# Routing pieces of a transformer kernel moved to other slots of the attention

**Profiler page.** One profiled execution on the slowest core, in us unless ns is written; L12 is line 12 of the kernel. 1 busy time (PEld: TensorE's weight loads), 2 busy tenths in 40 slices (PEclk: granted clock), 3 DMA queues, 4 the chain that ended last, 5 costly groups with the idle time before them and its releaser, 6 DMA issues.

```text
span 1089.9 us, 20994 instructions
## 1 busy us (share of the span) xinstructions
PE 892.0 (82%) x6059; PEld 714.4 (66%) x6059; DVE 797.5 (73%) x3228; ACT 678.1 (62%) x1923; POOL 597.1 (55%) x669
## 2 busy tenths in 40 slices
PE   3231259999979999999999999999999615999991
PEld 3121147777757888888778887787877514777771
DVE  6888738888847666667776677767777766888883
ACT  7221147777756877777777777677776304777771
POOL 1256625666665444454456754576756751666554
PEclk9655569999989999999999999999999856999996
DMA  9914726777645000000004000000000002777764
GB/s 325 353 43 143 286 77 228 239 243 261 206 142 192 2 2 2 2 2 2 1 2 170 17 12 2 2 16 17 11 2 17 26 30 75 239 238 245 265 220 145
DMA packets 58593, 122.67 MB, mean 113 GB/s; under 512 B 8296, under 2 KB 33264, under 8 KB 51568
## 3 DMA queue, kind: packets, MB, share of 16 engines
q1 hardware_dynamic: 47760, 100.38, 27.0%
q0 software_dynamic: 9984, 20.73, 5.6%
q10 hardware_dynamic: 736, 0.22, 0.1%
HBM read 77.67 MB, written 43.63 MB: 111 GB/s over the span
## 4 chain that ended last, share of the span: by engine, by line
PE 69%; DVE 14%; POOL 7%; issue 6%; ACT 2%; DMA 1%; POOLq 0%; DVEq 0%; SPq 0%; ACTq 0%
PE pair L791 9%; PE pair L809 9%; PE pair L843 7%; PE pair L820 7%; PE pair L731 4%; PE pair L732 4%; PE pair L733 4%; PE pair L700 3%; PE pair L702 3%; PE pair L701 3%; PE pair L711 3%; PE pair L712 3%; PE pair L719 3%; POOL pair_out L526 2%; POOL lists L518 2%
## 5 line engine op out<-in xcount | busy, mean ns | idle before, releaser
L573 POOL TENSOR_TENSOR big<-big,row_rec 128x256 f32<-128x256 f32 (+1 forms) x256 | 206.4, 828 | 224.0 <-DVE row_rec L1630 223.6
L1035 ACT ACTIVATE big<-xg_mem,neg_max 128x128 f32<-128x128 f32 (+1 forms) x512 | 226.8, 444 | 138.0 <-DVE neg_max L1571 138.0
L526 POOL DMA_INDIRECT pair_out<-yout_mem,row_i x184 | 189.5, 1030 | 154.7 <-DVE yout_mem L1499 111.0
L1571 DVE CUSTOM_DVE_ANT_0 xg_mem<-pair,later 128x128 f32<-128x128 f32 (+1 forms) x512 | 152.4, 354 | 82.5 <-PE pair L791 82.5
L518 POOL DMA_INDIRECT lists<-rec,pos_i x128 | 129.9, 1015 | 96.0 <-DVE pos_i L1256 61.7
L954 ACT ACTIVATE big<-pair,bias_at 128x512 f32<-128x512 f32 x184 | 126.8, 689 | 72.4 <-PE pair L702 68.4
L1480 DVE TENSOR_TENSOR ring_lo<-big,ring_hi 128x512 fp32r<-128x512 f32 x184 | 127.5, 694 | 53.1 <-ACT ring_hi L959 42.9
L791 PE MATMUL pair<-xg_mem 64*128 64x256 f32 (+1 forms) x1024 | 119.0, 351 | 0.5 <-DVE neg_max L1571 0.5
L791 PEld LDWEIGHTS pair<-xg_mem 64*128 64x128 f32 x1024 | 88.7, 187 | 39.8 <-issue 31.9
L843 PE MATMUL pair<-ident,big 128*128 128x128 f32 x768 | 106.6, 276 | 2.4 <-POOL big L573 2.3
L1035 ACT ACTIVATION_READ_ACCUMULATOR big<-xg_mem,neg_max 128x1 f32 x512 | 95.6, 187 | 0.0
(11 more groups left out here) (268 smaller groups left out, 2006.5 us busy)
## 6 DMA issues: line engine op xcount, KB each, us to landing
wring_mem<-wrec SPq DMA_DIRECT2D x46, 1024.0 KB, 6.9
lists<-empty SPq DMA_DIRECT2D x46, 264.0 KB, 5.1
xg_mem<-lists SPq DMA_DIRECT2D x46, 264.0 KB, 2.8
stage_mem<-pair_out SPq DMA_DIRECT2D x14, 512.0 KB, 7.5
wrec<-wring_mem SPq DMA_DIRECT2D x4, 1024.0 KB, 10.1
wrec<-att_w SPq DMA_DIRECT2D x4, 1024.0 KB, 11.1
pair_out<-yout_mem,row_i POOLq DMA_INDIRECT x184
x_tok<-in_x SPq DMA_DIRECT2D x4, 512.0 KB, 11.0
```

The source lines that it names most:

```text
L526: G.indirect_dma_start(pair_out[:, :], to, yout[n % 2][:, q, :], None).then_inc(y_stored[n % 2], 16)
L573: last = G.tensor_tensor(p_sb[k][:, :, cols], p_sb[k][:, :, cols], r, ALU.mult)
L1035: last = A(p_sb[k][:, j, cols], s_sb[k][:, j, cols], ACT.Exp, bias=neg_max[:, k, j, t:t + 1], scale=-1.0, accum_out=row_sum[:, k, j, t:t + 1])
L1571: last = V.tensor_tensor_reduce(s_sb[k][:, j, cols], s_bank[j][:, cols], later[:, cols], 1.0, 3e38, ALU.add, ALU.min, accum_out=neg_max[:, ...
```

**Timings so far.**

- time, median of 3: 1092.83 us
- profiled execution: 1091.99 us, span 1089.9 us
- PE busy (matmul): 892.0 us, 82%
- DVE busy (VectorE): 797.5 us, 73%
- ACT busy (ScalarE): 678.1 us, 62%
- POOL busy (GpSimd): 597.1 us, 55%
- chain that ended last: PE 69%, DVE 14%, POOL 7%, issue 6%

**Task.**

```python
# x: 16 sequences x 256 tokens x 128, f32
def ffn(x):                                   # mixture of 8 experts, 2 for each token
    x_hyper = project_to_ball(x @ Wp + bp)
    # hyperbolic distance of x_hyper to the 8 centroids:
    arg  = 1 + 2 * max(|x|^2 + |c|^2 - 2 x.c, 0) / ((1 - |x|^2) * (1 - |c|^2) + EPS)
    top_v, top_i = top_k(-arccosh(arg), 2)
    comb = one_hot(top_i) weighted by softmax(top_v)
    h = gelu(x @ W1[e] + b1[e])               # 128 -> 512, exact gelu
    return sum over e of comb[e] * (h @ W2[e] + b2[e])

def attn(x):                                  # 16 heads of 64, causal
    latent = x @ w_kv_down;  k, v = split(latent @ w_kv_up);  q = x @ w_q
    return softmax(mask(q @ k.T * 64**-0.5)) @ v @ w_out

x = x + 0.5 * ffn(layernorm(x))               # first expert layer
x = x + attn(layernorm(x))
x = x + 0.5 * ffn(layernorm(x))               # second expert layer, same weights
```

**Change tried.** Seven of the nine `PIECE_AT` offsets of the first three groups are others (the first and the sixth stay); the five places become six, since `carry`, until now in one piece with `pair_rows`, is a place of its own, and they lie at 14, 14, 16, 17, 18, 19 where they lay at 14, 15, 16, 20, 21. For the smaller groups carry stays in the slot of the pair rows. `first_owners(1)` follows the last place of the first group, so that it goes from slot 59 to 57. The scatters of the rows (`ROWS_AT`) stay where they are. Besides, the blocks that must be stored before a group of results is fetched are counted from the end of the routing group that holds the group's last tile: for the second layer the five counts are 11, 15, 21, 21, 23 where they were 11, 15, 19, 21, 23 by the tiles' own ends.

```diff
-        GROUP_BLOCKS = [[(TOP * P * (t0 + m) - E) // BLOCK + E for t0, m in gs] for gs in BACK_GROUPS]
+        def begun(f, tile):
+            end = min(t0 + m for t0, m in TOKEN_GROUPS[f] if t0 + m >= tile)
+            return (TOP * P * end - E) // BLOCK + E
+
+        GROUP_BLOCKS = [[begun(f, t0 + m) for t0, m in gs] for f, gs in enumerate(BACK_GROUPS)]
...
-        PIECES, PLACES = 9, 5
-        PIECE_AT = 3 * [[0, 4, 5, 6, 7, 8, 11, 12, 15]] + [[0, 1, 1, 2, 3, 4, 4, 5, 5], [0, 1, 1, 1, 2, 2, 2, 2, 2]]
-        PLACE_AT = 3 * [[14, 15, 16, 20, 21]] + [[6, 6, 7, 7, 8], [3, 3, 4, 5, 6]]
+        PIECES, PLACES = 9, 6
+        PIECE_AT = 3 * [[0, 1, 2, 3, 6, 8, 9, 10, 11]] + [[0, 1, 1, 2, 3, 4, 4, 5, 5], [0, 1, 1, 1, 2, 2, 2, 2, 2]]
+        PLACE_AT = 3 * [[14, 14, 16, 17, 18, 19]] + [[6, 6, 7, 7, 8, 8], [3, 3, 4, 5, 6, 6]]
...
                 if p == 4:
                     pair_rows(GROUPS + g, m)
+                if p == 5:
                     carry(g)
```

**Forecast.** TensorE was taken to set the pace in the attention, pausing for VectorE's copy. Of 8 us of pauses in three groups, 2 us would remain, so 6 us gained: 1086.8 us, range 1085.0 to 1090.0.

**Effect.** New time over old: 0.9957, so close to no change.

The changed kernel takes 1087.96 us (median of 5 runs) against 1093.11 us before: 5.15 us less, a ratio of 0.9957 with a 95% interval of 0.9942 to 0.9971. The profiled execution took 1089.94 us, the longest of its five (the others lie between 1087.82 and 1088.12 us), so the two traces differ by only 2.0 us in span (1089.9 and 1087.9 us).

A forecast was written before the change was run, and what follows sets the result against it.

The forecast's parts named there:

- TensorE sets the pace and loses time where it waits for VectorE's copy of the turned probabilities: Attention: TensorE runs almost without pause, losing time mainly at the product with the values; 12.4 us in 18 pauses.
- The size of the pauses open to the change, 8 us: First three attention groups: 2.7 us of TensorE pauses each, mainly behind offsets 15, 20 and 21; 8 us in all.
- Weights, pair rows and carry fit into the slots with the values and the sum into x: Longer attention slots: VectorE has 1.5 us to spare against an estimated 1.7, 1.2 and 1.4 us of small instructions.
- removes no work, it spreads it: Attention slots: the change moves small work to other slots without reducing it; 6 us gained.
- a remainder of 0.6 us of pause a group: First three attention groups: TensorE pause expected to stay after the change, 2 us in all.
- TensorE's pauses aren't made up later, so the gain reaches the end whole.: From the attention to the kernel's end: pauses saved on TensorE shorten the whole time by the full 6 us.
- Splitting carry off: Attention: carry, up to 8 small VectorE instructions (1.4 us), leaves offset 21, followed by a 1.19 us pause in group two.
- The later third fetch costs nothing: Second expert stage: the later fetch's sums, two of 0.69 us per half, fit VectorE's 8.66 us wait; nothing added.
- The other side: Attention and end: VectorE's lag keeps pauses as long, later fetch crowds last stores by 1.5 us; time about 1094.5 us.

**Why the prediction was right, with one term missing and one too large.**

The kernel gained 5.15 us (1093.11 to 1087.96 us); 6 us were forecast, and the time lies in the range. The main cause is that the routing places on VectorE (weights, pair rows and carry above all) stand in new slots, and carry in one of its own, so that VectorE's copy comes in time for TensorE. The new slots of the nine pieces ahead of the places only cost: with the places moved alone the kernel took 1086.34 us against 1092.13 us beside it, 5.8 us less, and with the pieces moved alone 1093.56 us against 1092.45 us, 1.1 us more.

- **TensorE sets the pace and loses time where it waits for VectorE's copy of the turned probabilities.** Right. In the part of the attention that holds the moved work, between the same two instructions, these pauses fell from 8.9 to 1.2 us, all pauses of TensorE from 8.9 to 4.7 us, and the time by 3.92 us. Engines' busy time did not change (TensorE 892.0 and 892.1 us).
- **The size of the pauses open to the change, 8 us.** Right: the 15 pauses of the three groups add up to 8.4 us in the trace of the kernel before.
- **Weights, pair rows and carry fit into the slots with the values and the sum into x.** Right, and better than forecast. In the changed kernel the pauses for the copy add up to 0.7 us in the three groups, where 2 us had been left for all that would remain, and none of them follows the weights, the pair rows or carry: 0.20 us stands behind `first_owners` in the slot of the moments, 0.29 and 0.22 us behind the list addresses. The weights' nine small instructions run from 551.87 to 553.62 us, as estimated (1.7 us), and no pause follows; carry is seven instructions in 1.1 us, where up to eight and 1.4 us had been taken. The Trainium skill, page "Perfetto Trace Analysis", section "Optimizing Scalar/DVE Operations", says that where VectorE isn't saturated but causes bubbles on other engines, breaking up its instructions may let work complete sooner. The trace agrees for a group of instructions divided over two slots (no single instruction was broken up): with carry alone set one slot behind the pair rows, and all else as before but for a fetch count that costs nothing, the kernel took 1089.90 us, 2.2 us less than the 1092.13 us beside it.
- **The step that missed: the change "removes no work, it spreads it", with a remainder of 0.6 us of pause a group.** The sum looked at VectorE alone and left 2 us in all. The ninth piece of the routing arithmetic triggers a power on GpSimd that takes 2.9 us for 16 columns, and its new slot is one in which GpSimd also has a LayerNorm (0.7 and 1.6 us) and the scaling of the probabilities (1.6 us): 6.8 us in a slot of about 4.4 us. GpSimd starts the next scaling 2.15 us later than before, and TensorE pauses 1.02 and 1.03 us in the first two groups and 0.4 and 0.2 us in the third, 2.6 us in all. Three more pauses, 0.9 us together, stand before the transpose of the LayerNorm's result. They come from the pieces too, but not from the power: with the ninth piece a slot later they are the same within 0.02 us, and the trace has the third piece right ahead of the reciprocal for which GpSimd's scaling waits. These 3.5 us of new pauses stand against 1.3 us of small pauses behind the old slots of the pieces, which are gone. With the ninth piece a slot later the two pauses of 1 us vanished, the stretch became 1.87 us shorter, and the kernel took 1086.21 us against 1092.13 us beside it. So the remainder was 4.2 us, not 2: 0.7 us for the copy, 2.6 us for the power and 0.9 us at the LayerNorm.
- **What was luck.** The remainder for the copy was 1.3 us too large, and 3.5 us of pauses released by GpSimd were missing from the sum; the pauses fell by 4.2 us and not by 6. That the time still lies well inside the range owes something to this partial offset, and something to the medians, which show 5.15 us where the traces show 3.92 us in the stretch. Where the rest lies was not found; the kernel before itself had medians of 1092.13 to 1093.11 us in different rounds.
- **"TensorE's pauses aren't made up later, so the gain reaches the end whole."** Not borne out by the traces: of 3.92 us in the stretch, 0.97 us is lost again in the 37 us behind it, and the profiled spans differ by 2.0 us.
- **Why GpSimd's order matters.** The scaling's input was ready at 530.74 us, and it began at 533.25 us, as the power ended. The Trainium skill, page "Perfetto Trace Analysis", section "Tensor Engine Instruction (MATMUL, LD_WEIGHTS)", calls the execution queues of ScalarE, VectorE and GpSimd strictly first in, first out; the trace agrees, with 2.5 us between the two times.
- **Splitting carry off.** It was forecast as part of the gain, not weighed by itself. In the old slots it is worth 2.2 us, since pair rows and a carry of seven instructions stood in one short slot; joined again in the new slots it cost 0.56 us of the stretch (the kernel took 1088.44 us, ratio 0.9963 where the changed kernel has 0.9957), and pauses of 0.71 and 0.61 us came back in the second and third group.
- **The later third fetch costs nothing.** Right: with it alone the ratio is 1.0000 (0.9990 to 1.0009), and VectorE's wait before its last sum shrank from 8.66 to 4.01 us while the sum itself did not move.
- **The other side, that four loaded slots in a row let VectorE's lag grow until each pause is as long as before, did not come.** The copy's pauses shrank in all three groups, and of the four slots only the first, with the list addresses, is followed by one (0.29 and 0.22 us in the second and third group).

What stays open: in the profiled executions, the 37 us behind the stretch with the moved pieces took 36.65 us before and 37.62 us after (37.22 us with the places alone, 36.60 us with carry split alone), though all its pieces are the same. The granted clock falls to half in it behind the pauses in every kernel, at slightly different moments. The eight products behind the three longest pauses took 0.87, 1.55 and 0.87 us before and 1.55, 0.87 and 1.55 us after, which would account for 0.68 of the 0.97 us; but the mean clock of the 37 us (0.80 before, 0.77 after, 0.83 with the places alone) does not order the lengths. That the clock is the cause was not shown.

**What to carry to other kernels.**

When small side work is threaded into a software pipeline, price it slot by slot on every engine it touches, not only the one it is issued on: an instruction that a piece triggers elsewhere stands in that engine's own order, ahead of what the critical engine waits for. The slack of a slot is the idle time in front of the last instructions that others wait for, and slots that are longer on the bounding engine have more of it; two pieces that fit apart need not fit together. Moving a whole schedule at once can hide a loss: here the half that gained alone took 5.8 us off the time measured beside it and both halves together 5.15 us, with intervals that overlap, but with 2.2 us between their traces in the stretch that holds them.

**What the runs showed of the hardware that was not expected.**

GpSimd's power is dear for its size: 0.69 us for 2 columns, 2.28 us for 12 and 2.92 us for 16, about 0.16 us more for each column, while a small VectorE instruction takes 0.17 us for 8 columns as for 16. Pauses of TensorE of up to 1.3 us left its clock at the full level, 2.4 GHz (granted clock 1.00 between the landmarks, in every kernel). Behind a pause of 2.50 us in the last small groups the eight products at L814 took 1.55 us instead of 0.87 us in the changed kernel, as the clock fell to its lower level, 1.2 GHz (granted clock 0.53 over 852.5 to 855 us); in the kernel before they still took 0.87 us behind the same pause of 2.50 us, and 1.55 us only behind the next one, of 1.59 us.
